# Key projection of batch 0: context columns before latent columns in the first four tiles

**Profile.** One profiled execution on the slowest core, in us unless ns is written; L12 is line 12 of the kernel. 1 busy time (PEld: TensorE's weight loads), 2 busy tenths in 40 slices (PEclk: granted clock), 3 DMA queues, 4 the chain that ended last, 5 costly groups with the idle time before them and its releaser, 6 DMA issues.

```text
span 172.9 us, 3530 instructions; the slowest of 8 cores (171.8 to 172.9 us)
## 1 busy us (share of the span) xinstructions
PE 166.4 (96%) x1312; PEld 141.8 (82%) x1312; DVE 107.1 (62%) x260; ACT 108.8 (63%) x237; POOL 72.2 (42%) x90
## 2 busy tenths in 40 slices
PE   6799999999999999999999899999999999999993
PEld 6668879967777777778777578859999999999993
DVE  2599753532866653355485574535899898986553
ACT  3184988355987697876475564545876876743350
POOL 2087857802799869998364333058000000000000
PEclk9999999999999999999999999999999999999999
DMA  4999170077004910000000000089999000000001
GB/s 81 254 305 311 40 225 0 0 221 293 4 0 131 349 38 0 4 0 0 0 4 0 0 6 0 4 250 311 292 325 349 14 4 0 0 4 0 4 0 53
DMA packets 3969, 16.74 MB, mean 97 GB/s; under 512 B 582, under 2 KB 1390, under 8 KB 3184
## 3 DMA queue, kind: packets, MB, share of 16 engines
q1 hardware_dynamic: 3942, 16.50, 30.2%
q10 hardware_dynamic: 10, 0.02, 0.1%
HBM read 16.29 MB, written 0.23 MB: 96 GB/s over the span
## 4 chain that ended last, share of the span: by engine, by line
PE 89%; DMA 3%; DVE 3%; ACT 2%; issue 1%; SPq 0%; POOL 0%
PE bank L424 17%; PE bank L426 16%; PE bank L425 16%; PE bank L560 8%; PE bank L603 8%; PE bank L577 8%; PE bank L476 4%; PE bank L485 4%; PE bank L468 4%; DMA ctx_raw<-in_ctx 3%; PE bank L439 1%; PE bank L766 1%; PE bank L768 1%; SPq L376 0%; PE bank L718 0%
## 5 line engine op out<-in xcount | busy, mean ns | idle before, releaser
L1122 DVE TENSOR_REDUCE nmax<-bank 112x1 f32<-112x487 f32 x32 | 19.8, 659 | 20.0 <-PE bank L560 20.0
L1443 POOL TENSOR_SCALAR prob<-prob,rinv 112x487 f32<-112x487 f32 x32 | 21.6, 690 | 23.7 <-DVE rinv L1129 23.7
L857 ACT ACTIVATE prob<-bank,nmax 112x487 f32<-112x487 f32 x32 | 21.1, 663 | 12.3 <-DVE nmax L1122 12.3
L425 PE MATMUL bank<-xnT_h,w_l 128*128 128x224 f32 (+1 forms) x94 | 25.7, 274 | 0.0
L426 PE MATMUL bank<-xnT_l,w_h 128*128 128x224 f32 (+1 forms) x94 | 25.7, 273 | 0.0
L424 PE MATMUL bank<-xnT_h,w_h 128*128 128x224 f32 (+1 forms) x94 | 25.7, 273 | 0.0
L1478 POOL TENSOR_TENSOR w_l<-raw,w_h 128x360 fp32r<-128x360 f32 x24 | 22.3, 960 | 5.4 <-ACT w_h L885 5.4
L1002 ACT ACTIVATE sl<-bank 128x224 f32<-128x224 f32 (+1 forms) x26 | 9.3, 356 | 17.3 <-PE bank L426 17.1
L426 PEld LDWEIGHTS bank<-xnT_l,w_h 128*128 128x128 f32 (+1 forms) x94 | 17.9, 190 | 0.0
L424 PEld LDWEIGHTS bank<-xnT_h,w_h 128*128 128x128 f32 (+1 forms) x94 | 17.8, 189 | 0.0
L425 PEld LDWEIGHTS bank<-xnT_h,w_l 128*128 128x128 f32 (+1 forms) x94 | 17.8, 189 | 0.0
(11 more groups left out here) (150 smaller groups left out, 413.2 us busy)
## 6 DMA issues: line engine op xcount, KB each, us to landing
raw<-in_experts SPq DMA_DIRECT2D x5, 1392.0 KB, 9.4
raw<-in_experts SPq DMA_DIRECT2D x5, 768.0 KB, 10.9
wq<-in_wq SPq DMA_DIRECT2D x1, 1024.0 KB, 9.2
raw<-in_wv SPq DMA_DIRECT2D x2, 512.0 KB, 10.5
raw<-in_wo SPq DMA_DIRECT2D x2, 512.0 KB, 6.0
raw<-in_wk SPq DMA_DIRECT2D x3, 256.0 KB, 5.8
ctx_raw<-in_ctx SPq DMA_DIRECT2D x3, 120.0 KB, 2.2
ctx_raw<-in_ctx SPq DMA_DIRECT2D x1, 360.0 KB
```

What stands on the lines that cost most here:

```text
L425: pe.matmul(out_ap, s_lo, m_hi, start=False, stop=False)
L857: act.activation(prob[:, n % 4, 0:SK], score_banks(b, j)[u][0:L, 0:SK], ACT.Exp, bias=nmax[:, n:n + 1], accum_out=rsum[:, n:n + 1]).then_i ...
L1122: dve.tensor_reduce(nmax[:, n:n + 1], score_banks(b, j)[u][0:L, 0:SK], AX.X, ALU.max, negate=True).then_inc(maxed, 1)
L1443: pool.tensor_scalar(prob[:, n % 4, 0:SK], prob[:, n % 4, 0:SK], rinv[:, n:n + 1], 1.0, ALU.mult, ALU.mult).then_inc(normed, 1)
```

**Timings so far.**

| | us |
|---|---|
| median of 3 runs | 174.98 (174.53 to 175.33) |
| the profiled execution's own time | 174.69 |
| its span on the slowest core (3) | 172.9 |
| spans of the 8 cores | 171.8 to 172.9 |
| PE busy | 166.4 (96%) |
| DVE, ACT, POOL busy | 107.1, 108.8, 72.2 |

**Reference program.**

```python
xn = _layernorm(ctx_1024, ln1_w, ln1_b)          # per batch: S = 375 context rows, D = 256
ln = _layernorm(_layernorm(x), ln2_w, ln2_b)     # per batch: L = 112 latent rows
q = ln @ Wq                                      # INNER = 1024 = 16 heads of 64
kv = concatenate([xn, ln], axis=-2) @ Wkv        # 487 rows
k, v = split(kv, 2, axis=-1)
x = x + tanh(g_xattn) * (softmax(q k^T / 8) v) @ Wo
x = x + tanh(g_ffn) * moe(_layernorm(x))         # shared expert and 2 of 4 experts, SwiGLU
```

**Modification.**

- The third of the three strided loads of batch 0's context rows is issued on ScalarE's queue, behind the small load of the last five rows, and no longer as the third on SyncE's.
- The first four key tiles take the high product in two steps: columns 0 to 373 (context) of all four, then columns 374 to 487 of all four. TensorE turns the latent rows between the second and third tile of the first step.
- VectorE normalises the three context tiles, then takes the statistics of the latents, then scales its half of the context, and only then normalises the latents. ScalarE takes the square root for the latents after the first weight part and its half of the context.
- The banks of tiles 2 to 7 change, with the waits that guard them, and the warming matmuls ahead go from 13 to 12.

```diff
--- before.py
+++ after.py
@@ -31,7 +31,8 @@
 CT = 3
 PAIRS = 8
 TOKENS = 4
-WARM = (13, 3)
+WARM = (12, 3)
+AHEAD_TILES = 4
 
 
 LINE = 64
@@ -252,6 +253,7 @@
         kproj, k_hi_done, k_lo_done, vproj, v_out = map(sem, (
             "kproj", "k_hi_done", "k_lo_done", "vproj", "v_out"))
         qproj, q_hi_done, q_lo_done = map(sem, ("qproj", "q_hi_done", "q_lo_done"))
+        kv_ctx_act, kv_ctx_dve = map(sem, ("kv_ctx_act", "kv_ctx_dve"))
         scored, maxed, exped, inverted, normed, turned = map(sem, (
             "scored", "maxed", "exped", "inverted", "normed", "turned"))
         turned_out = [sem(f"turned_out{u}") for u in range(2)]
@@ -327,7 +329,7 @@
 
         def k_bank(b, j):
             if b == 0:
-                return (bank[4:6] + bS + bank[6:8])[j % 6]
+                return (bank[4:6] + bT + bS)[j % 6]
             return bank[4 + (j % 2 if j < HP else 0)]
 
         def keys_before(j):
@@ -372,7 +374,7 @@
                 sp.dma_start(wk_raw(part), Wk[part - 1].rearrange("p (c n) -> p c n", c=C)
                              ).then_inc(wk_in[part], 16)
 
-            for r in range(CT):
+            for r in range(CT - 1):
                 sp.dma_start(ctx_raw[0:SR - ODD, 0, r, :],
                              ctx_in[0, 0:CT * (SR - ODD), :].rearrange("(p r) d -> p r d", r=CT)
                              [:, r, :]).then_inc(ctx_row[r], 16)
@@ -425,9 +427,11 @@
                 pe.matmul(out_ap, s_lo, m_hi, start=False, stop=False)
                 return pe.matmul(out_ap, s_hi, m_lo, start=False, stop=stop)
 
-            def turn_rows(b):
-
-                for r in range(CT + 1):
+            def turn_rows(b, tiles=range(CT + 1)):
+
+                if b == 1:
+                    pe.wait_ge(k_lo_done, 4)
+                for r in tiles:
                     n = SR if r < CT else L
                     if r < CT:
                         pe.wait_ge(context_done, CT * b + r + 1)
@@ -455,10 +459,10 @@
 
                 if b == 0 and j >= 6:
                     pe.wait_ge(k_lo_done, j - 5)
-                elif b == 0 and j >= 2:
-
-
-                    pe.wait_ge(val_act if j in (2, 5) else val_dve, 1)
+                elif b == 0 and j >= 4:
+
+
+                    pe.wait_ge(val_act if j == 4 else val_dve, 1)
                 if b == 1:
                     pe.wait_ge(k_lo_done, keys_before(j))
                 if b == 1 and j < 2:
@@ -467,6 +471,28 @@
                 for c in range(C):
                     pe.matmul(k_bank(b, j)[:, 0:KW], wkv_h[:, 0, c, j * P:(j + 1) * P],
                               kv_h[:, c, b, :], start=(c == 0), stop=False)
+
+            EVEN = S - S % 2
+
+            def keys_with_context(j):
+
+                if j == 0:
+                    pe.wait_ge(kv_ctx_act, 1)
+                    pe.wait_ge(kv_ctx_dve, 1)
+                if j % 2 == 0:
+                    pe.wait_ge(wk_hi, j // 2 + 1)
+                for c in range(C):
+                    pe.matmul(k_bank(0, j)[:, 0:EVEN], wkv_h[:, 0, c, j * P:(j + 1) * P],
+                              kv_h[:, c, 0, 0:EVEN], start=(c == 0), stop=False)
+
+            def keys_with_latents(j):
+
+                if j == 0:
+                    pe.wait_ge(kv_hi_act, 1)
+                    pe.wait_ge(kv_hi_dve, 1)
+                for c in range(C):
+                    pe.matmul(k_bank(0, j)[:, EVEN:KW], wkv_h[:, 0, c, j * P:(j + 1) * P],
+                              kv_h[:, c, 0, EVEN:KW], start=False, stop=False)
 
             def keys_with_rests(b, j):
 
@@ -516,9 +542,12 @@
                 if b == 0 and s == 0:
                     pe.wait_ge(wv_lo, half + 1)
 
-                if b == 0 and n % KT < 2:
-
-                    pe.wait_ge(k_lo_done, n + 3 if n < KT else n + 1)
+                if b == 0 and n < 2:
+
+                    pe.wait_ge(k_lo_done, n + 5)
+                elif b == 0 and n % KT < 2:
+
+                    pe.wait_ge(kv_lo_pool, 1)
                 elif b == 0:
                     pe.wait_ge(v_out, n - 1)
                 elif n == 0:
@@ -633,10 +662,16 @@
 
             pe.wait_ge(const_set, 8)
             keep_clock(WARM[0])
-            turn_rows(0)
+            turn_rows(0, range(CT))
             keep_clock(WARM[1])
 
-            for j in range(HP):
+            for j in range(AHEAD_TILES):
+                keys_with_context(j)
+                if j == AHEAD_TILES // 2 - 1:
+                    turn_rows(0, [CT])
+            for j in range(AHEAD_TILES):
+                keys_with_latents(j)
+            for j in range(AHEAD_TILES, HP):
                 keys_with_hi(0, j)
             for j in range(HP):
                 keys_with_rests(0, j)
@@ -816,15 +851,21 @@
                     act.wait_ge(kvt_done, C * B)
                 weights_in(wq_h[:, :, cols], wq[:, :, cols], wq_in, wq_hi)
 
-            def values_in(dst, b):
+            def context_in(dst, b):
 
                 act.wait_ge(ctx_turned if b == 0 else kvt_done, C * b + 1)
-                act.activation(dst[:, 0, b, 0:S], turned_context(b, 0), ACT.Identity,
-                               bias=lnw[:, 1, 0:1], scale=lnw[:, 0, 0:1])
+                return act.activation(dst[:, 0, b, 0:S], turned_context(b, 0), ACT.Identity,
+                                      bias=lnw[:, 1, 0:1], scale=lnw[:, 0, 0:1])
+
+            def latents_in(dst, b):
                 if b == 0:
                     act.wait_ge(kvt_done, 1)
                 return act.activation(dst[:, 0, b, S:SK], turned_latents(b, 0), ACT.Identity,
                                       bias=lnw[:, 3, 0:1], scale=lnw[:, 2, 0:1])
+
+            def values_in(dst, b):
+                context_in(dst, b)
+                return latents_in(dst, b)
 
             def keys_hi(b, j):
                 act.wait_ge(kproj, PAIRS * b + j + 1)
@@ -877,6 +918,9 @@
 
             act.dma_start(ctx_raw[SR - ODD:SR, 0, :, :], ctx_in[0, CT * (SR - ODD):CT * SR, :]
                           .rearrange("(p r) d -> p r d", r=CT)).then_inc(ctx_loaded[0], 16)
+            act.dma_start(ctx_raw[0:SR - ODD, 0, CT - 1, :],
+                          ctx_in[0, 0:CT * (SR - ODD), :].rearrange("(p r) d -> p r d", r=CT)
+                          [:, CT - 1, :]).then_inc(ctx_row[CT - 1], 16)
             act.wait_ge(const_set, 8)
             def early_expert_hi(e, i):
                 if i == 0:
@@ -899,12 +943,13 @@
             act.wait_ge(c_aggr, CT)
             act.activation(ve[:, 0, 0:CT], mv[:, 0, 0:CT, 1], ACT.Sqrt, bias=eps[0:SR, 0:1]
                            ).then_inc(c_root, 1)
+            key_weights_hi(0)
+            context_in(kv_h, 0).then_inc(kv_ctx_act, 1)
             act.wait_ge(x_aggr, 1)
             act.activation(ve[0:L, 0, CT:CT + 1], mv[0:L, 0, CT, 1:2], ACT.Sqrt,
                            bias=eps[0:L, 1:2], scale=1 + EPS).then_inc(x_root, 1)
-            key_weights_hi(0)
-            values_in(kv_h, 0).then_inc(kv_hi_act, 1)
             key_weights_hi(1)
+            latents_in(kv_h, 0).then_inc(kv_hi_act, 1)
             values_in(val, 0).then_inc(val_act, 1)
             key_weights_hi(2)
             key_weights_hi(3)
@@ -1072,17 +1117,23 @@
                                   rstd[:, b, r:r + 1], ALU.subtract, ALU.mult
                                   ).then_inc(context_done, 1)
 
-            def values_in(dst, b):
+            def context_in(dst, b):
 
                 dve.wait_ge(ctx_turned if b == 0 else kvt_done, C * (b + 1))
                 if b == 0:
                     dve.wait_ge(wk_in[0], 16)
-                dve.tensor_scalar(dst[:, 1, b, 0:S], turned_context(b, 1), lnw[:, 0, 1:2],
-                                  lnw[:, 1, 1:2], ALU.mult, ALU.add)
+                return dve.tensor_scalar(dst[:, 1, b, 0:S], turned_context(b, 1), lnw[:, 0, 1:2],
+                                         lnw[:, 1, 1:2], ALU.mult, ALU.add)
+
+            def latents_in(dst, b):
                 if b == 0:
                     dve.wait_ge(kvt_done, C)
                 return dve.tensor_scalar(dst[:, 1, b, S:SK], turned_latents(b, 1), lnw[:, 2, 1:2],
                                          lnw[:, 3, 1:2], ALU.mult, ALU.add)
+
+            def values_in(dst, b):
+                context_in(dst, b)
+                return latents_in(dst, b)
 
             def values_hi(b, c):
                 dve.wait_ge([val_act, val_dve][c], b + 1)
@@ -1183,16 +1234,15 @@
                 if r > 0:
                     context_var(0, r - 1)
             context_var(0, CT - 1)
-            latent_stats(0)
             first_context_rstd()
             for r in range(CT):
                 context_norm(0, r)
-                if r == 0:
-                    latent_var(0)
+            latent_stats(0)
+            latent_var(0)
+            context_in(kv_h, 0).then_inc(kv_ctx_dve, 1)
             first_latent_rstd()
             latent_norm(0)
-
-            values_in(kv_h, 0).then_inc(kv_hi_dve, 1)
+            latents_in(kv_h, 0).then_inc(kv_hi_dve, 1)
```

**Forecast.** TensorE, busy for 96% of the span, was taken to bound the kernel. The last sweep starting some 0.5 us sooner, cut by later waits, summed to about 0.3 us less: 174.7 us, range 173.8 to 175.6.

**After the run.** Run time stayed within half a per cent, up by 0.46%.

| | before | with the change |
|---|---|---|
| median of 9 runs, us | 174.63 (174.49 to 175.33) | 175.67 (175.09 to 176.25) |
| ratio | | 1.0046, 95% interval 1.0024 to 1.0068 |
| spans of the 8 cores in the profiled execution | 171.8 to 172.9 | 172.8 to 174.4 |

The change makes the kernel about 1.0 us slower. The lost time lies ahead of the first value tile: TensorE begins that tile 1.16 us later on the mean of the cores (22.85 us for 21.69), and the mean span of the cores is 1.19 us longer (173.50 for 172.31). The profiled execution with the change took 176.25 us, the longest of its nine, so its trace is somewhat worse than the median. Core 3, whose rows of before stand ahead, is shown again here, although core 5 is the slowest now. First its timeline after the change (start us, duration us, engine, line, operation; in brackets the idle time before it and what ended it).

The account below looks back on a forecast made before the run.

Parts of the forecast that it names:

- TensorE bounds the kernel and the change acts only on its idle time in the first 14 us: Whole span: TensorE is busy for 96%, so only its idle time in the first 14 us can be won.
- The row lands 1.5 us sooner on the other queue: Start, third context row's load: on ScalarE's queue it lands near 4.8 us, about 1.5 us sooner.
- The first weight part, issued about 0.6 us sooner, lands near 7.2 us, and the keys start near 8.6: SyncE's queue: weights land near 7.2 us instead of 7.8, so TensorE's keys start near 8.6 instead of 10.3.
- The latents come 0.3 us later: ScalarE and VectorE: root 0.3, reciprocal 0.2, normalising 0.4 after about 8.6 give 9.5 us against 9.2.
- GpSimd waits for the latents, then needs 4.2 us, with 0.78 us of slack: Before the last key sweep: GpSimd needs 2.54 + 1.67 us, ends about 13.9; TensorE wanted its result at 14.41.
- The split adds matmuls, under 0.5 us, in time that was idle: First key sweep on TensorE: the extra matmuls take under 0.5 us, in time that was idle.
- The fourth key part's rest is the next limit: Behind batch 1's normalised rows: begun at 17.39, wanted near 19.1; moved 0.2 later, leaving about 0.2 to 0.4 us.
- The other side: latents 1.3 us later, past the slack, 175.8 us: Row lands no earlier on shared DMA engines; GpSimd ends near 15, kernel about 175.8 us; chance of slower 0.14.

**Why the prediction was wrong.**

**The cause.** The change put the latents behind the context on ScalarE and VectorE. GpSimd starts the rests of the key weights only when the latents are normalised, a wait that guards none of its operands there; it began 1.73 us later (10.39 us for 8.66, mean of the cores), ended its half of `kv_l` (the values' rests, made right behind those of the weights) at 14.48 instead of 12.90, and TensorE, which had taken it up 0.78 us after it was ready, began the low sweep (`keys_with_lo`, its third pass over the keys) 1.02 us later. Time rose from 174.63 to 175.67 us. With that one wait taken out, and all else of the change in place, the kernel took 174.66 us beside 174.45 of the kernel before (ratio 1.0006, 0.9994 to 1.0017). With the new order and the split but the load not moved, and the wait in place, it took 175.26 beside 174.45 (1.0060, 1.0037 to 1.0082).

- *TensorE bounds the kernel and the change acts only on its idle time in the first 14 us.* Right that no later stage took the shift back or added much to it: in the profiled executions the low sweep came 1.02 us later, the first value tile 1.16 and the end of the mean core 1.19. The medians of nine differ by 1.04.
- *The row lands 1.5 us sooner on the other queue.* Over-sized. On the mean of the cores ScalarE's square root for the context, which needs all three rows, came 0.6 us sooner with the change, and 1.0 with the load moved alone. The 1.5 was worked out on core 3, where the row's statistics began at 6.36 us, the latest of the eight; on the mean of the cores they began at 5.55. A core picked because it ended last is a poor place to read what a single load costs.
- *The first weight part, issued about 0.6 us sooner, lands near 7.2 us, and the keys start near 8.6.* Wrong, and the first step on the path that failed. Issued 0.77 us earlier on core 3 (2.10 for 2.87), it landed later: on the mean of the cores at about 8.0 us for 7.1. Both engines need it to scale the context, so the keys began at 9.44, not 8.6, and hardly sooner than before (9.49): what the split could have won was gone ahead of it. In the six other traces with parts of the change the part landed at 7.3 to 7.6, so part of the 8.0 belongs to that execution.
- *The latents come 0.3 us later.* This is the term that decided. It was 1.72 us (VectorE began to normalise them at 9.73 for 8.01, mean of the cores). The serial steps were sized about right (from the start of ScalarE's context scaling to the start of the latents' rows 9.93 - 8.87 = 1.1 us on core 3, where 7.9 to 9.1 was forecast), but they hang on the weight part now, on which the latents hadn't hung at all before. And 9.5 was set beside core 3's 9.2, the latest of all cores; beside the mean of 8.4 (8.01 + 0.41) the same 9.5 would already have been 1.1 us late, more than TensorE had to spare. A run bears this out: with the new order but the load not moved ScalarE had the weight part at 7.32 us, near the forecast, and still the latents' rows began at 9.28 and the low sweep 0.54 us later than before.
- *GpSimd waits for the latents, then needs 4.2 us, with 0.78 us of slack.* Right in mechanism and in GpSimd's time (2.55 + 1.67 on core 3). Of the 0.78 us only 0.63 could be used up, as 0.15 pass between `kv_l`'s end and the low sweep even where TensorE waits for it. On core 3 1.12 us later less 0.63 is just the 0.49 by which the low sweep moved.
- *The split adds matmuls, under 0.5 us, in time that was idle.* Sized right, but the time was not idle. With GpSimd's wait taken out the keys began 0.47 us sooner than before (9.02 for 9.49), yet the low sweep only 0.06 sooner (13.62 for 13.68): from the first keys to the low sweep TensorE took 4.60 us instead of 4.19, with the turning of the latents now between the keys. So in that run the split gave back what the earlier start had won.
- *The fourth key part's rest is the next limit.* It is a limit, but a small one, and moved by more than the forecast 0.2 us: on core 3 GpSimd began it at 18.52 for 17.39, 1.13 us later, and TensorE idled 0.28 us for it.
- *The other side: latents 1.3 us later, past the slack, 175.8 us.* That is what happened, by this mechanism, at 175.67 us, though not because the row came no earlier: it did come earlier, and the weights later. That its number came so close is in part luck: it was counted from 174.98, and the nine runs before have a median of 174.63, so it forecast a rise of 0.8 us and 1.04 were measured. The forecast of 174.7 stood on three favourable sizes at once: the row's gain, the weights' landing and the 0.3 us for the latents.

The Trainium skill ("DMA: Bandwidth & Descriptors", Issuing engines are not separate DMA queues) says that transfers issued by different engines run on the same 16 DMA engines and interleave, and that a second issuing engine only saves the time of the issue. The traces agree. Over the five traces with the load moved and the three with it in place (means of the cores), the row's issue ended at 1.66 us for 2.28, 0.62 sooner, and the context's root began at 5.59 for 6.21, 0.62 sooner: the row won the time of its issue and no more. The 1.0 us of the load moved alone is the best of the five, and the others range from 0.13 to 0.93. The first weight part, issued 0.69 us sooner, landed at 7.60 for 7.29, so it won not even that.

**What to carry to other kernels.**

Before a producer is moved back in an engine's order, list who waits for it, and look also for waits that only order the work and guard no data: here a third engine started on the latents, and its 4.2 us were the tight path, 0.78 us ahead of TensorE, while the engine that the change served was not. A result that now stands behind a load has that load's arrival as its earliest time, and the load's spread over cores and runs as its own. Read the arrival of a load on all cores and not on the slowest alone. The 0.78 us were the same on every core (0.77 to 0.79), but the row's statistics began anywhere from 4.83 to 6.36 us, and the slowest core had the most to gain from an earlier row: it lost 0.49 us at the low sweep, the mean core 1.02.

**What the runs showed of the hardware.**

- For the weights an earlier issue was no earlier arrival. The first weight part was issued 0.77 us sooner on core 3 and needed 6.2 us instead of 4.9. On the mean of the cores and of the traces with the third row's load moved it needed 5.5 us (issued at 2.08, landed at 7.60), and 4.5 with that load in place (2.77 and 7.29).
- The granted clock changed within minutes. Four variants of the kernel were timed beside the kernel before in a first comparison, and two of them again in a second. In the first the mean granted clock of the kernel before was at most 0.987 on every core of its 35 executions; in the second, about six minutes later and by the record on the same chip, it was 0.990 or more in 16 of 18, and the median time was 174.45 us instead of 178.28.
- The kernel that let TensorE idle ahead of the low sweep kept more clock. In the first comparison the granted clock between 14 and 24 us was 0.86 to 0.89 on every core with the load moved alone, with the latents in their old place and with GpSimd not held, none of which let TensorE wait for `kv_l`; with the order alone, where it idled about 0.55 us for it on every core, it was 1.00 on six cores and 0.92 on two. In all 12 executions of this kernel 50 of 96 cores had a mean clock of 0.99 or more, and none of 280 of the kernel before. There this kernel, 0.6% slower where the clock held, came out level or better (0.9974, 0.9938 to 1.0011). The rows of core 5, first with the load moved alone, then with the order alone (stretch us, length, PE busy us (x matmuls), granted clock, DMA share, GB/s):

```profile
0.00:14.00 14.00, 11.65 (x58) 1.00 0.85 228
14.00:24.00 10.00, 10.00 (x47) 0.87 0.68 205
```

```profile
0.00:14.00 14.00, 10.85 (x62) 1.00 0.80 219
14.00:24.00 10.00, 9.93 (x48) 1.00 0.66 215
```

That the idle time ahead of the low sweep kept the clock is argued from these traces and was not tested by itself. TensorE's busy time before 14 us does not decide it: with the latents in their old place core 6 was busy for only 10.64 us of it and had 0.87 afterwards, and with the order alone core 2 was busy for 11.85 and kept 1.00.
